# Attention in units of two heads (softmax) and of four heads (linear), with the products of neighbouring heads issued alternately

**Trace summary.** How to read it: one execution, slowest core, us unless ns; L and a number is a source line. 1 busy time by engine, 2 the same in 40 slices (tenths; PEclk the granted TensorE clock), 3 DMA queues, 4 the chain that set the end, 5 groups by cost and what they waited for, 6 DMA issues and landing times. The chain is left out here.

```text
span 5139.4 us, 39912 instructions
## 1 busy us (share of the span) xinstructions
PE 4109.8 (80%) x12103; PEld 2001.3 (39%) x12103; DVE 3642.3 (71%) x2851; ACT 2627.6 (51%) x4749; POOL 2565.3 (50%) x1265
## 2 busy tenths in 40 slices
PE   2598898989898898988989897968797522599795
PEld 1133333333333333333333332547354400279352
DVE  0199999999999999999999994521331499522353
ACT  0367676766767676666767673423202157312242
POOL 4178888887888888788888872011000011011000
PEclk9899999999999999999999998889657555699896
DMA  2223223232312323231332321036001000149100
GB/s 44 88 82 129 87 104 123 85 131 80 143 73 104 122 86 130 82 145 69 111 115 90 126 88 40 1 90 195 0 0 56 10 0 1 28 133 232 33 1 9
DMA packets 94979, 419.49 MB, mean 82 GB/s; under 512 B 18812, under 2 KB 39733, under 8 KB 58509
## 3 DMA queue, kind: packets, MB, share of 16 engines
q1 hardware_dynamic: 86292, 402.00, 22.8%
q0 software_dynamic: 5792, 8.30, 0.5%
q10 hardware_dynamic: 2680, 6.62, 0.5%
HBM read 400.87 MB, written 16.01 MB: 81 GB/s over the span
## 5 line engine op out<-in xcount | busy, mean ns | idle before, releaser
L832 POOL TENSOR_TENSOR H<-H,CR 128x2048 f32<-128x2048 f32 x352 | 1591.6, 4529 | 351.9 <-DVE H L892 351.6
L892 DVE TENSOR_TENSOR_SCAN H<-DA,DB 128x2048 f32<-128x2048 f32 x384 | 1696.5, 4418 | 80.8 <-PE Y L715 72.7
L715 PE MATMUL Y<-H,ident 128*128 128x512 f32 x3072 | 1453.6, 625 | 101.7 <-POOL H L832 101.7
L767 ACT ACTIVATE DA<-DT,A 128x512 f32<-128x512 f32 x1536 | 974.6, 710 | 147.0 <-DVE H L892 145.8
L715 PEld LDWEIGHTS Y<-H,ident 128*128 128x128 f32 x3072 | 607.8, 201 | 945.6 <-issue 781.8
L879 DVE TENSOR_TENSOR DB<-DTUP,BR 128x2048 f32<-128x2048 f32 x384 | 882.3, 2298 | 82.1 <-ACT DTUP L775 60.8
L419 PE MATMUL R<-FO,WIN 96*128 96x512 f32 x792 | 369.9, 603 | 37.6 <-ACT G L467 32.6
L436 PE MATMUL R<-U,DG 128*128 128x508 f32 (+3 forms) x792 | 356.7, 593 | 6.4 <-ACT U L427 6.4
L419 PEld LDWEIGHTS R<-FO,WIN 96*128 96x128 f32 x792 | 148.9, 191 | 242.7 <-issue 176.2
L436 PEld LDWEIGHTS R<-U,DG 128*128 128x128 f32 x792 | 148.2, 190 | 204.9 <-issue 174.9
L2702 POOL MEMSET round_up<- 128x1 f32 x1 | 0.1, 98 | 435.1 <-POOLq L52 435.1
(11 more groups left out here) (497 smaller groups left out, 6036.8 us busy)
## 6 DMA issues: line engine op xcount, KB each, us to landing
BR<-bc_rows SPq DMA_DIRECT2D x130, 1024.0 KB, 6.9
CR<-bc_rows SPq DMA_DIRECT2D x130, 1024.0 KB, 6.4
WU<-s_up SPq DMA_DIRECT2D x25, 1152.0 KB, 9.3
WD<-s_down SPq DMA_DIRECT2D x25, 576.0 KB, 7.1
WD<-a_w SPq DMA_DIRECT2D x23, 579.0 KB, 4.2
WU<-a_w SPq DMA_DIRECT2D x23, 576.0 KB, 5.2
DG<-m_diag SPq DMA_DIRECT2D x17, 768.0 KB, 4.4
WIN<-m_in SPq DMA_DIRECT2D x17, 576.8 KB, 4.7
```

The source lines that it names most:

```text
L715: ins = nc.tensor.matmul(Y[:, :], c["ident"][:, :], H[:, v % RING, r, :], start=(n == 0), stop=(n == STATE - 1))
L767: nc.scalar.activation(DA[:, v % RING, r, :], DT[:, m, half[j % 2]], ACT.Exp, scale=A[:, t % 2, at:at + 1]).then_inc(s["da_ready"], 1)
L832: nc.gpsimd.tensor_tensor(H[:, v % RING, :, :], H[:, v % RING, :, :], CR[:, q, :, :], ALU.mult).then_inc(s["hc_done"], 1)
L892: nc.vector.tensor_tensor_scan(H[:, v % RING, :, :].rearrange("p r t -> p (r t)"), DA[:, v % RING, :, :].rearrange("p r t -> p (r t)"), DB ...
```

**Starting point.**

| what | value |
|---|---|
| median of 3 timed runs | 5122.24 us (5118.09 to 5131.02) |
| the profiled execution's own time | 5141.17 us |
| its span | 5139.4 us |
| mean granted TensorE clock | 0.872 |
| busy: PE, VectorE, ScalarE | 4109.8, 3642.3, 2627.6 us |
| softmax, width 32: first score product to last PR transpose | 3230.2 us to about 3360 us |
| softmax, width 64 | 4859.9 us to about 4989 us |
| linear attention, its heads | about 3705 us to 3862.4 us |

**Computes.**

```python
# softmax attention (both, biases and projections left out)
attn = jax.nn.softmax(jnp.einsum('bhnd,bhmd->bhnm', q, k) * hd ** (-0.5), axis=-1)
o = jnp.einsum('bhnm,bhmd->bhnd', attn, v)

# linear attention: q_f, k_f are elu(..) + 1, one row per token
kv_cum = jnp.cumsum(k_f[..., :, None] * v_f[..., None, :], axis=2)
out_num = jnp.einsum('bhld,bhlde->bhle', q_f, kv_cum)
k_cum = jnp.cumsum(k_f, axis=2)
out_den = jnp.sum(q_f * k_cum, axis=-1, keepdims=True) + 1e-06
attn = out_num / out_den
```

**Patch.** The softmax stage works in units of two neighbouring heads. S has two buffers of two banks each, in place of three of one bank. The score products go head a, head b, head a, head b; the maxima are one instruction over 1,024 elements; four exponentials follow; the two multiplications per head by the reciprocal become one multiplication per unit with a broadcast operand. The transposes of the first head are copied by VectorE, those of the second by ScalarE. The values of all heads that share an O tile (two at width 64, four at width 32) are issued together, alternating between heads, and ScalarE now copies O out.

The linear stage works in units of four heads. The scores are still issued head by head, two products each; the values alternate between the four heads; ScalarE takes the copy of O and the addition of 1e-6 from VectorE.

```diff
-    NP, NT = 3, 2
+    n = len(pairs) // 2
+    NP, NT = 3, 3
     SKEW = 2
     with ExitStack() as ctx:
-        S = [psum(nc, ctx, f"S{i}", [P, 2, SEQ], F32) for i in range(3)]
-        T = [psum(nc, ctx, f"T{i}", [P, 2, SEQ], F32) for i in range(3)]
+        S = [psum(nc, ctx, f"S{i}", [P, 4, SEQ], F32) for i in range(2)]
+        T = [psum(nc, ctx, f"T{i}", [P, 2, SEQ], F32) for i in range(2)]
         O = [psum(nc, ctx, f"O{i}", [P, HALF], F32) for i in range(2)]
...
-        PT = sbuf(nc, ctx, "PT", [P, NT, 2, SEQ], F32)
...
+        PR = sbuf(nc, ctx, "PR", [P, NP, 4, SEQ], F32)
+        PT = sbuf(nc, ctx, "PT", [P, NT, 2, 2, SEQ], F32)
+        neg_max = sbuf(nc, ctx, "neg_max", [P, n, 4], F32)
+        total = sbuf(nc, ctx, "total", [P, n, 4], F32)
...
+            def scores(u):
+                if u >= 2:
+                    pe.wait_ge(s["exp_done"], 4 * (u - 1))
                 for q in range(2):
                     for k in range(2):
...
+                        b, h = pairs[2 * u + k]
+                        t, rows = head_rows(h, width)
+                        at = b * SEQ + q * P
+                        ins = nc.tensor.matmul(S[u % 2][:, 2 * k + q, :], QT[rows, t, at:at + P],
+                                               KT[rows, t, b * SEQ:(b + 1) * SEQ], start=True, stop=True)
+                ins.then_inc(s["scores_in"], 1)
+            def turn(u):
+                pe.wait_ge(s["probs_done"], u + 1)
+                for i, copied in ((0, "dve_copied"), (1, "act_copied")):
+                    if u >= 1:
+                        pe.wait_ge(s[copied], u)
+                    for q in range(2):
+                        for k in range(2):
+                            ins = nc.tensor.transpose(T[i][:, k, q * P:(q + 1) * P],
+                                                      PR[:, u % NP, 2 * i + q, k * P:(k + 1) * P], c["ident"][:, :])
+                    ins.then_inc(s["turned"], 1)
+            def values(g):
+                last = (g + 1) * per // 2
                 if g >= 2:
                     pe.wait_ge(s["out_read"], g - 1)
...
+                pe.wait_ge(s["dve_copied"], last)
+                pe.wait_ge(s["act_copied"], last)
                 for k in range(2):
...
+                    for i in range(g * per, (g + 1) * per):
+                        b, h = pairs[i]
+                        rows = head_rows(h, width)[1]
+                        ins = nc.tensor.matmul(O[g % 2][rows, 0:SEQ], V[:, 2 * b + k, h * width:(h + 1) * width],
+                                               PT[:, i // 2 % NT, i % 2, k, :], start=(k == 0), stop=(k == 1))
                 ins.then_inc(s["out_in"], 1)
...
+            for u in range(n + SKEW + 1):
+                if u < n:
+                    scores(u)
+                if SKEW <= u < n + SKEW:
+                    turn(u - SKEW)
+                if u > SKEW and (u - SKEW) * 2 % per == 0:
+                    values((u - SKEW) * 2 // per - 1)
...
+            def exponentials(u):
+                act.wait_ge(s["max_done"], u + 1)
+                if u >= NP:
+                    act.wait_ge(s["turned"], 2 * (u - NP + 1))
+                for r in range(4):
+                    nc.scalar.activation(PR[:, u % NP, r, :], S[u % 2][:, r, :], ACT.Exp, bias=neg_max[:, u, r:r + 1],
+                                         accum_out=total[:, u, r:r + 1]).then_inc(s["exp_done"], 1)
+            def copy_out(u):
+                act.wait_ge(s["turned"], 2 * (u + 1))
+                if u >= NT:
+                    act.wait_ge(s["out_in"], group_of(u - NT) + 1)
+                nc.scalar.copy(PT[:, u % NT, 1, :, :], T[1][:, :, :]).then_inc(s["act_copied"], 1)
+            def read_out(g):
+                b, h = pairs[g * per]
+                act.wait_ge(s["out_in"], g + 1)
+                nc.scalar.copy(OT[:, h // per, b * SEQ:(b + 1) * SEQ], O[g % 2][:, 0:SEQ]).then_inc(s["out_read"], 1)
...
+            def maxima(u):
+                dve.wait_ge(s["scores_in"], u + 1)
+                nc.vector.tensor_reduce(neg_max[:, u, :], S[u % 2][:, :, :], AX.X, ALU.max, negate=True
                                         ).then_inc(s["max_done"], 1)
...
+            def divide(u):
+                dve.wait_ge(s["exp_done"], 4 * (u + 1))
+                nc.vector.reciprocal(total[:, u, :], total[:, u, :]).then_inc(s["inverse_done"], 1)
+                dve.wait_ge(s["inverse_done"], u + 1)
+                inverse = total[:, u, :].rearrange("p (r o) -> p r o", o=1).to_broadcast([P, 4, SEQ])
+                nc.vector.tensor_tensor(PR[:, u % NP, :, :], PR[:, u % NP, :, :], inverse, ALU.mult
+                                        ).then_inc(s["probs_done"], 1)
+            def copy_out(u):
+                dve.wait_ge(s["turned"], 2 * u + 1)
+                if u >= NT:
+                    dve.wait_ge(s["out_in"], group_of(u - NT) + 1)
+                nc.vector.tensor_copy(PT[:, u % NT, 0, :, :], T[0][:, :, :]).then_inc(s["dve_copied"], 1)
...
-            S = [psum(nc, inner, f"S{i}", [P, HALF]) for i in range(4)]
+            S = [psum(nc, inner, f"S{i}", [P, HALF]) for i in range(per)]
             O = [psum(nc, inner, f"O{i}", [P, HALF]) for i in range(2)]
             DEN = [psum(nc, inner, f"DEN{i}", [P, HALF]) for i in range(2)]
-            PT = sbuf(nc, inner, "PT", [P, 4, 3 * P])
-            OC = sbuf(nc, inner, "OC", [P, 2, SEQ])
+            PT = sbuf(nc, inner, "PT", [P, 2, per, 3 * P])
+            OC = sbuf(nc, inner, "OC", [P, 3, SEQ])
             R = sbuf(nc, inner, "R", [P, 2, SEQ])
+            IR = sbuf(nc, inner, "IR", [P, SEQ])
...
             def _(pe):
...
+                def scores(g):
+                    b, t = groups[g]
                     b0 = b * SEQ
...
+                    for j in range(per):
+                        rows = slice(HW * j, HW * j + HD)
+                        if g >= 1:
+                            pe.wait_ge(s["masked"], per * (g - 1) + j + 1)
+                        nc.tensor.matmul(S[j][:, 0:2 * P], K[rows, t, b0:b0 + P], Q[rows, t, b0:b0 + SEQ],
+                                         start=True, stop=True)
+                        nc.tensor.matmul(S[j][:, 2 * P:3 * P], K[rows, t, b0 + P:b0 + SEQ],
+                                         Q[rows, t, b0 + P:b0 + SEQ], start=True, stop=True
+                                         ).then_inc(s["scores_in"], 1)
+                def values(g):
+                    b, t = groups[g]
                     if g >= 2:
                         pe.wait_ge(s["copied"], g - 1)
...
+                    pe.wait_ge(s["masked"], per * (g + 1))
+                    for at, blocks, part in ((0, slice(0, SEQ), slice(0, 2 * P)), (1, slice(P, SEQ), slice(2 * P, 3 * P))):
+                        for j in range(per):
+                            cols = slice((t * per + j) * HW, (t * per + j + 1) * HW)
+                            ins = nc.tensor.matmul(O[g % 2][HW * j:HW * (j + 1), blocks], V[:, 2 * b + at, cols],
+                                                   PT[:, g % 2, j, part], start=(at == 0), stop=(at == 1))
+                    ins.then_inc(s["out_in"], 1)
                 def denominators(g):
                     pe.wait_ge(s["copied"], g + 1)
                     if g >= 2:
                         pe.wait_ge(s["eps_added"], g - 1)
...
+                    nc.tensor.matmul(DEN[g % 2][:, 0:SEQ], DROW[:, :], OC[:, g % 3, :], start=True, stop=True
                                      ).then_inc(s["den_in"], 1)
...
+                for g in range(n + 2):
+                    if g < n:
+                        scores(g)
+                    if g >= 2:
+                        denominators(g - 2)
+                    if 1 <= g <= n:
+                        values(g - 1)
...
+            @block.scalar
+            def _(act):
+                def copy_out(g):
+                    act.wait_ge(s["out_in"], g + 1)
+                    if g >= 3:
+                        act.wait_ge(s["out_done"], g - 2)
+                    nc.scalar.copy(OC[:, g % 3, :], O[g % 2][:, 0:SEQ]).then_inc(s["copied"], 1)
+                def add_eps(g):
+                    act.wait_ge(s["den_in"], g + 1)
+                    if g >= 2:
+                        act.wait_ge(s["inverse_done"], g - 1)
+                    nc.scalar.activation(R[:, g % 2, :], DEN[g % 2][:, 0:SEQ], ACT.Identity, bias=c["tiny"][:, 0:1]
+                                         ).then_inc(s["eps_added"], 1)
+                for g in range(n + 1):
+                    if g >= 1:
+                        add_eps(g - 1)
+                    if g < n:
+                        copy_out(g)
             @block.vector
             def _(dve):
...
+                def mask(g):
+                    for j in range(per):
+                        dve.wait_ge(s["scores_in"], per * g + j + 1)
+                        if g >= 2 and j == 0:
+                            dve.wait_ge(s["out_in"], g - 1)
```

(143 more changed lines are left out.)

**Predicted.** TensorE was taken to bound the touched stages; 5122 us less 70 in softmax and 37 in the linear stage gave 5015 us, range 4955 to 5075.

**Effect.** The edit saved 3.7% of the run time.

| | before | changed |
|---|---|---|
| median of the timed runs, us | 5121.03 (5118.09 to 5131.02) | 4930.13 (4919.78 to 4950.93) |
| ratio, 95% interval | | 0.9629 (0.9595 to 0.9663) |
| the profiled execution: time, span, us | 5141.17, 5139.4 | 4919.78, 4918.1 |
| softmax, width 32, us | 134.0 | 88.1 |
| softmax, width 64, us | 131.2 | 82.5 |

The change takes 191 us off. The three stages, in the two traces, are 45.9 + 48.7 + 101.2 = 195.8 us shorter. (Measured from the first score product to the first projection product at width 32, and to the start of the last copy of O at width 64; in the linear stage from the first mask to the start of the last OT.) The spans differ by 221 us, because the profiled run of before was above its median and that of after is the fastest of its four; the rest lies in parts that the change doesn't touch.

The account below looks back on a forecast made before the run.

Parts of the forecast that it names:

- TensorE sets the pace in all three stages: Both kinds of touched stage: TensorE binds, busy 78.18 of 80 us in softmax at width 64, 143.06 of 147 in linear.
- passes overlap only where the head changes: about 5 slots for 8 passes: Score and value products: issue stays in order, two passes per f32 product on one place; softmax scores 2.12 to 1.35 us.
- the sum: Softmax unit of two heads: scores 1.35 us, transposes 1.18, values 1.2, in all 3.75 against 5.3; whole kernel 5122 - 70 - 37.
- a quarter of its 147 us, 37 us: Linear stage: only edges between heads overlap in the scores, values overlap better; estimated saving 37 us of 147.
- a full clock: Linear stage: if the denser array brings the full clock there, the saving is up to 80 us.
- Softmax, 70 us net: Two softmax stages: 1.55 us saved in each of 24 units per stage, 74 us, less some start-up.
- VectorE comes next: Softmax units: VectorE is next after TensorE at 3.5 us, less the copy of O, so it doesn't take the gain back.
- The slower way, a softmax stage that loses its clock: Softmax with PE less busy: at half of clock 0.96 a unit takes 6.4 us, kernel 5138 us; chance of slower 0.04.

**Why the prediction was off.**

The way was right (faster), the size wasn't: 5015 us was forecast, range 4955 to 5075, and 4930 measured. The main cause of the outcome is that products of neighbouring heads now run side by side on TensorE over their whole length. With the rest of the change kept, but the products of all heads sent to one place of the array, the kernel was only 49 us faster than the kernel before (5084.0 against 5132.5 us, ratio 0.9916), where side by side it is 191 us faster. In the traces the three stages took 137.6, 125.8 and 91.9 us in one place and take 88.1, 82.5 and 54.4 side by side. That is 130 us of the 196 by which the stages became shorter, and in the two softmax stages all but 2 us of their gain (92.8 of 94.6). The one-place variant also zeroes outputs ahead of the stages, which accounts for another 13 us between the two kernels: TensorE stood idle for 32.3 us in all ahead of the three stages, against 19.1.

- **TensorE sets the pace in all three stages.** Right for the kernel before: it was busy 78 of 80 us at width 64 and 143 of 147 in the linear stage, and shortening its work shortened the stages from 134, 131 and 156 us to 88, 82 and 54.
- **The step that failed: "passes overlap only where the head changes: about 5 slots for 8 passes".** Each f32 product is two passes on one place. The prediction took it that passes start in the program's order, so that a second pass on one place holds up the next head. They don't wait for each other like that. In the softmax at width 64, eight passes of scores took 1.14 us where eight on one place took 1.99. That is four slots and not five: 1.07 to 1.10 us to the next work where the sum had 1.35. The values took 1.01 instead of 1.2. With the four heads of the linear stage the error was larger, as the sum let only one edge per head overlap. There the program issues two score products of one head, then two of the next, and the trace has all eight passes of 256 columns started by 3660.7 us and the first pass of 128 columns, of the first head and ahead of most of them in the program, at 3661.1. The scores of four heads went from four times 1.57 us to 1.62, their values from four times 1.42 to 1.44. This factor of nearly four is not all overlap: one after the other in one place, with no other kind of work between, they take 5.1 and 5.07 us. With the alternation taken out everywhere the stages took 92.0, 82.7 and 54.6 us, so the order among products of different heads hardly matters.
- **The linear stage, "a quarter of its 147 us, 37 us".** Measured 101 us, which is 64 of the 85 us by which the sum was short. The linear stage alone, with softmax as before, took 98 us off the kernel. The prediction allowed up to 80 us, but for another reason, a full clock; the clock did not rise (0.50 throughout).
- **Softmax, 70 us net.** Measured 45.9 + 48.7 = 94.6 us. A unit of two heads was forecast at 3.75 us and takes 3.25; over 48 units that is the whole of the difference. TensorE's own share of a unit is 3.1 us: scores and values as above, and transposes of 1.0 where the sum took 1.18 from two separate runs of 0.59.
- **"VectorE comes next", at 3.5 us a unit less the copy of O.** Right: it is busy 3.11 us per unit. The sum put TensorE at 3.75, above it; with TensorE at 3.1 VectorE already holds the stage back. At width 32 it was busy 26.65 of 28 us with TensorE at 21.75, and TensorE waits 1.28 us for it in every second unit; at width 64 both are equally busy (74.65 and 75.05 of 82.6).
- **The slower way, a softmax stage that loses its clock.** It didn't come: 1.00 at width 64, and 1.00 at width 32 after the first 20 us (0.52). Its price, 6.4 us for a unit at half clock, has no row behind it and was too high for width 32: in those 20 us a unit's scores and transposes took 3.9 us and the values of two units 1.86, so 4.8 us a unit, less than the 5.3 of before at full clock.

The traces of before had held the evidence against the failed step, twice. The integer attention, a layer that the change doesn't touch, issues its scores head by head too, and its four passes of two heads all start within 0.2 us; two passes on one place start 0.21 us apart there (two value passes span 0.61 us, one 0.40), so in strict order the fourth would have started after 0.4. And the first three heads of the linear stage of before, with nothing between them, had all six passes of 256 columns in 1.24 us, as long as one head's two passes later on.

The Trainium skill, page "TensorEngine Tiling (Array Packing)", section "Key Properties", says that tiles operate independently and can load weights and multiply in parallel; this case's traces agree, 16 passes of values in 1.51 us against 5.14 in one place. The Trainium skill, page "TensorE: Matmul & The Clock Gate", section "Part 3: Packing small matmuls — row/col tiling", says that matmuls start and end strictly in program order. Here the measurement decides, and it differs: passes of the fourth head started by 3660.7 us, a pass of the first head that precedes them in the kernel's text at 3661.1.

How the linear stage's 101 us divide can't be read off the one-place variant's 91.9 us, because its clock rose to 0.91 there. An estimate at half clock, from the lengths above and 1.15 us for the denominators: a group of four heads took 13.1 us before, would take 11.4 in one place and takes 4.21 side by side. Over 12 groups that is 21 us for the larger groups and 86 for running side by side, 107 in sum where 101 was measured. Why the clock rose in one place and in neither of the other two kernels wasn't found.

**What to carry to other kernels.**

Where small products read other row groups of TensorE's array, or write other column groups, put them next to each other in its program, with no product of another kind between them (in the kernel before it was transposes on the whole array, or values over all 128 rows); their order among themselves may stay head by head. Count the cost as the longest chain on one group, not as the sum, and look first at the trace of the kernel that is there: a stage's fill, where several such products happen to stand together, shows the factor (six passes in 1.24 us, against two in 1.22). Then see which engine is next; here VectorE stood at 3.5 of 5.3 us before the change and held the softmax stages at 3.25 after it.

**What the runs showed of the hardware that was not expected.**

- Four row groups of 16 used rows each run f32 products of 256 columns, two passes each, in the time of one: 1.02 us to the next work, as one head took before. Four column groups of 32 do the same for values: 1.44 us for four heads, 1.42 for one.
- Passes on different row groups started out of the order of the kernel's text: all eight of 256 columns by 3660.7 us, the first of 128 columns, of the first head, at 3661.1.
- The granted clock of the linear stage was 0.50 side by side although TensorE was busy 43.45 of 47 us (30.00 of 30 from 3651 us on), and 0.50 before at 60.00 of 60; with the same products on one place it rose from 0.50 to 0.91 within some 35 us. A busy share does not foretell the clock in these traces.
- One multiplication of 128x1024 f32 with a broadcast factor took 1225 ns; the four of 128x256 with a scalar per row that it replaces took 350 ns each, 1400 in all.
